# Rows loaded once and spread on the chip, a new order of loads, and halved steps around a layer norm

**Profile.** The page is one execution under the profiler, slowest core; times in us unless marked ns, Lnnn a source line. Parts: engine busy times, 40 slices in busy tenths (PEclk is TensorE's granted clock), DMA queues, the critical chain, the costliest instruction groups (busy, mean ns, idle before and its releaser), DMA issues.

```text
span 97.1 us, 2079 instructions; the slowest of 8 cores (94.9 to 97.1 us)
## 1 busy us (share of the span) xinstructions
PE 87.9 (90%) x830; PEld 65.7 (68%) x830; DVE 57.2 (59%) x154; ACT 32.9 (34%) x82; POOL 13.0 (13%) x37
## 2 busy tenths in 40 slices
PE   5898989988949989979999999999998999989970
PEld 2485738677836859479589959976873999435450
DVE  0755287513854470264559697178687996866960
ACT  5120385204450134996031321403006782205000
POOL 3775044030000023000000000000000900000000
PEclk9999999999999999999999999999999998888886
DMA  2999999999999999999999998100000000000001
GB/s 52 159 305 283 302 336 328 338 292 363 340 308 338 316 332 329 310 356 337 324 321 297 364 321 300 74 0 0 0 0 0 7 0 0 0 0 0 3 0 54
DMA packets 3753, 18.91 MB, mean 195 GB/s; under 512 B 544, under 2 KB 928, under 8 KB 2464
## 3 DMA queue, kind: packets, MB, share of 16 engines
q1 hardware_dynamic: 3600, 18.72, 60.6%
q10 hardware_dynamic: 144, 0.07, 0.2%
HBM read 18.65 MB, written 0.13 MB: 193 GB/s over the span
## 4 chain that ended last, share of the span: by engine, by line
PE 48%; DMA 32%; SPq 10%; DVE 5%; issue 2%; ACT 1%; DVEq 0%
DMA w_qkv_g<-in_w_qkv 32%; PE ps L305 23%; SPq L240 10%; PE ps L311 8%; PE ps L513 6%; PE ps L573 4%; PE ps L502 3%; PE ps L492 1%; PE ps L522 1%; PE ps L598 1%; DVE xg L974 1%; DVE stats L981 1%; DVE w_emb L972 1%; DVE xmod L857 1%; PE ps L452 0%
## 5 line engine op out<-in xcount | busy, mean ns | idle before, releaser
L311 PE MATMUL ps<-warm 128*128 128x512 bf16 x54 | 16.4, 444 | 1.1 <-POOL warm L249 1.1
L305 PE MATMUL ps<-xmT,w_qkv_g 128*128 128x128 f32 x128 | 15.2, 277 | 0.6 <-DMA w_qkv_g<-in_w_qkv 0.5
L305 PEld LDWEIGHTS ps<-xmT,w_qkv_g 128*128 128x128 f32 x128 | 14.7, 192 | 1.2 <-DMA w_qkv_g<-in_w_qkv 0.7
L311 PEld LDWEIGHTS ps<-warm 128*128 128x128 bf16 x54 | 5.8, 109 | 7.1 <-issue 4.8
L873 DVE TENSOR_TENSOR qh<-ps,pack 128x512 f32<-128x512 f32 x4 | 2.8, 692 | 8.3 <-PE ps L305 5.9
L305 PE MATMUL ps<-w_qkv_g,xmT 128*128 128x512 f32 x16 | 7.6, 599 | 0.0
L686 ACT ACTIVATE kh<-ps,pack 128x128 f32<-128x128 f32 x16 | 4.6, 368 | 8.2 <-PE ps L305 8.2
L305 PE MATMUL ps<-ada_w,cond_rep 128*128 128x256 f32 x24 | 6.2, 388 | 0.0
L294 POOL TENSOR_TENSOR xc<-mod,rows 128x256 f32<-128x256 f32 x1 | 1.4, 1376 | 33.6 <-DVE mod L822 33.6
L513 PE MATMUL ps<-w_out,aT 128*128 128x256 f32 x24 | 5.9, 388 | 0.0
L513 PEld LDWEIGHTS ps<-w_out,aT 128*128 128x128 f32 x24 | 4.4, 190 | 1.0 <-issue 0.5
(11 more groups left out here) (179 smaller groups left out, 150.2 us busy)
## 6 DMA issues: line engine op xcount, KB each, us to landing
w_qkv_g<-in_w_qkv SPq DMA_DIRECT2D x4, 1536.0 KB, 31.9
w_out<-in_w_out SPq DMA_DIRECT2D x2, 1024.0 KB, 34.4
w_ff<-in_w_ff SPq DMA_DIRECT2D x2, 1024.0 KB, 41.7
ada_w<-in_ada_w SPq DMA_DIRECT2D x3, 512.0 KB, 15.1
wgu<-in_w_gate_up SPq DMA_DIRECT2D x1, 1408.0 KB, 23.2
rows<-in_rows SPq DMA_DIRECT2D x1, 1280.0 KB, 14.1
w_qkv<-in_w_qkv SPq DMA_DIRECT2D x2, 384.0 KB, 6.8
w_qkv<-in_w_qkv SPq DMA_DIRECT2D x1, 768.0 KB, 8.8
```

The source lines that it names most:

```text
L305: last = mm(dst, w, m, start=(k == 0), stop=(k == len(pairs) - 1))
L311: mm(ps[:, b, :], warm[:, :], warm[:, :].unsqueeze(1).broadcast_to([P, 4, P]), start=True, stop=True)
```

**Old kernel.**

| what | before |
|---|---|
| median of 3 runs | 98.88 us (98.47 to 99.14) |
| the profiled execution's own time | 98.82 us |
| its span on the slowest core | 97.1 us |
| spans of the 8 cores | 94.9 to 97.1 us |
| TensorE busy | 87.9 us (90%) |
| VectorE, ScalarE, GpSimd busy | 57.2, 32.9, 13.0 us |
| bytes read, mean rate | 18.65 MB, 193 GB/s over the span |
| load of the rows | 1280 KB, 14.1 us to landing |
| chain that ended last | PE 48%, DMA 32%, SPq 10%, DVE 5% |

**Task.**

```python
x = x + attn(cond(x, c))                  # 256 wide, 32 sequences of 32, 16 heads
x = x + ffn(cond2(x, c))
# cond:  xn = rmsnorm(x) * (1 + scale) + shift; q, k, v = xn @ W_qkv; q, k normalised; o = attention
#        result o + o @ W_out
# attn:  q, k, v = x @ w_qkv.T + b_qkv; causal attention; result o @ w_out.T + b_out
# cond2: shift1, scale1, gate1, shift2, scale2, gate2 = split(c @ ada_w + ada_b)
#        x1 = ln(x) * (1 + scale1) + shift1;  attention with 16 heads of 128 (qkv_w: 256 x 6144)
#        x = x + gate1 * (attn_out @ out_w + out_b)
#        x2 = ln(x) * (1 + scale2) + shift2
#        x = x + gate2 * (gelu(x2 @ ffn_w1 + ffn_b1) @ ffn_w2 + ffn_b2)
# ffn:   h = rmsnorm(x) * norm_weight; weights rounded to -1, 0, 1 by the mean of |w|
#        (w_gate_up, w_down), activations rounded to 8 bits; relu(gate)^2 * up, then w_down
```

**Change tried.** The rows are loaded into one partition (in room that group 3's weights take later) and GpSimd spreads them over 128 partitions in three pieces; the load of group 3 waits for that and for the two products that end in `x1_made`. The keys' weights of both attentions have loads of their own, ahead of queries' and values'. Group 1's weights go ahead of the quantised part's, whose sums move to groups 1 and 2 on ScalarE. The products that bring `x` and `b_out` into the first layer norm's input stand earlier, and statistics, modulation, transposes and copies of both layer norms are cut in two. One of four value blocks goes from ScalarE to VectorE. Some `keep_warm` products are added, some left out. (`w_qkv1` and `w_qkv2` are laid out by keys, queries, values, and the host arranges the weights to match.)

```diff
-    "pack1": (P, N1), "pack3": (P, N3), "rows": (P, NR),
+    "pack1": (P, N1), "pack3": (P, N3), "rows": (1, NR),
...
+        row1 = w_qkv[NG - 1][0:1, :, :, :].rearrange("p k c n -> p (k c n)")[:, 0:NR]
+        b_out_row = part(row1, ATR, "b_out")
...
-        y2_ps = bank(0, cols=D)
+        y2_ps, y2_all = [bank(4, cols=P), bank(5, cols=P)], ps[:, 4:6, 0:P]
-        xmT_ps = {1: bank(4, cols=D), 2: bank(5, cols=D)}
+        xmT_ps = {1: [bank(6, cols=N), bank(7, cols=N)], 2: [bank(5, cols=N), bank(4, cols=N)]}
...
-            ("in_w_qkv1_k0", w_qkv1[:, 0, :], a["w_qkv1"][0]),
-            ("in_w_qkv1_k1", w_qkv1[:, 1, :], a["w_qkv1"][1]),
-            ("in_w_qkv2", w_qkv2[:, :, :], a["w_qkv2"]),
+            ("in_w_k1", w_qkv1[:, K1, :, :], a["w_k1"]),
+            ("in_w_qv1", w_qkv1[:, Q1:V1 + 1, :, :], a["w_qv1"]),
             ("in_w1_fold", w1_fold[:, :, :], a["w1_fold"]),
+            ("in_rows", row1[:, :], a["rows"]),
+            ("in_w_k2", w_qkv2[:, K1, :, :], a["w_k2"]),
             ("in_w1_apply", w1_apply[:, :, :], a["w1_apply"]),
+            ("in_w_qv2", w_qkv2[:, Q1:V1 + 1, :, :], a["w_qv2"]),
             ("in_ada0", ada_w[:, 0, :, :], a["ada_w"][0]),
-            ("in_rows", rows[:, :], a["rows"]),
             ("in_w_out2", w_out2[:, :, :], a["w_out2"]),
             ("in_pack3", pack3[:, :], a["pack3"]),
             ("in_ada1", ada_w[:, 1, :, :], a["ada_w"][1]),
             ("in_ada2", ada_w[:, 2, :, :], a["ada_w"][2]),
             ("in_w_qkv_g0", w_qkv[0][:, :, :, :], a["w_qkv"][0]),
+            ("in_w_qkv_g1", w_qkv[1][:, :, :, :], a["w_qkv"][1]),
             ("in_wgu", wgu[:, :, :], a["w_gate_up"]),
-            ("in_wdn", wdn[:, :, :], a["w_down"]),
-            ("in_w_qkv_g1", w_qkv[1][:, :, :, :], a["w_qkv"][1]),
             ("in_w_out0", w_out[:, 0:H // 2, :], a["w_out"][0]),
             ("in_w_qkv_g2", w_qkv[2][:, :, :, :], a["w_qkv"][2]),
+            ("in_wdn", wdn[:, :, :], a["w_down"]),
...
+                if name == "in_w_qkv_g3":
+                    sp.wait_ge(sem("rows_spread"), 3)
+                    sp.wait_ge(sem("x1_made"), 2)
                 sp.dma_start(dst, src).then_inc(sem(name), 16)
...
             loaded(pool, "in_rows")
+            for first, end in ((0, ADA), (ADA, 6 * D), (6 * D, NR)):
+                G.partition_broadcast(rows[:, first:end], row1[0:1, first:end], channels=P).then_inc(sem("rows_spread"), 1)
+            pool.wait_ge(sem("rows_spread"), 3)
             G.tensor_scalar(nw[:, :], norm_w, 1.0, None, ALU.mult).then_inc(sem("nw_kept"), 1)
...
-            keep_warm(5, 7)
+            keep_warm(7, 7)
...
             keep_warm(2, 7)
+            loaded(pe, "in_w_k1")
             for k in range(KD):
-                loaded(pe, f"in_w_qkv1_k{k}")
                 pe.wait_ge(sem("xn_made"), k + 1)
-                last = mm(k_ps, xn[:, k, :], w_qkv1[:, k, K_COLS], start=(k == 0), stop=(k == KD - 1))
+                last = mm(k_ps, xn[:, k, :], w_qkv1[:, K1, k, :], start=(k == 0), stop=(k == KD - 1))
             last.then_inc(sem("qk_made"), 1)
-            accumulate(q_ps, [(xn[:, k, :], w_qkv1[:, k, Q_COLS]) for k in range(KD)]).then_inc(sem("qk_made"), 1)
+            loaded(pe, "in_w_qv1")
+            accumulate(q_ps, [(xn[:, k, :], w_qkv1[:, Q1, k, :]) for k in range(KD)]).then_inc(sem("qk_made"), 1)
+            accumulate(v_ps[0], [(xn[:, k, :], w_qkv1[:, V1, k, :]) for k in range(KD)]).then_inc(sem("v_made1"), 1)
+
+            def ada(c, first, end):
+
                 loaded(pe, f"in_ada{c}")
-                return accumulate(gate2_ps if c == 2 and part else ada_ps[c][:, cols], [(cond_rep[:, k, :], ada_w[:, c, k, cols]) for k in range(KD)])
+                for q in range(first, end, 2 if (end - first) % 2 == 0 else 1):
+                    n = 2 * P if (end - first) % 2 == 0 else P
+                    cols = slice(q * P, q * P + n)
+                    dst = gate2_ps if c == 2 and q >= 2 else ada_ps[c][:, cols]
+                    last = accumulate(dst, [(cond_rep[:, k, :], ada_w[:, c, k, cols]) for k in range(KD)])
+                return last
...
-            ada(0, 0)
+            ada(0, 0, 1)
             turn(1)
-            keep_warm(1, 1)
-
+            ada(0, 1, 2)
...
+            loaded(pe, "in_w_qv2")
             pe.wait_ge(sem("o2T_kept"), 1)
                            ).then_inc(sem("q2T_made"), 1)
+            ada(0, 2, 3)
             pe.wait_ge(sem("qT_kept2"), 1)
             pe.wait_ge(sem("kT_kept2"), 2)
             scores(2)
-            accumulate(v_ps[1], [(o2T[:, k, :], w_qkv2[:, k, V_COLS]) for k in range(KD)]).then_inc(sem("v_made2"), 1)
-            ada(0, 1).then_inc(sem("mod_made0"), 1)
+            accumulate(v_ps[1], [(o2T[:, k, :], w_qkv2[:, V1, k, :]) for k in range(KD)]).then_inc(sem("v_made2"), 1)
+            ada(0, 3, 4).then_inc(sem("mod_made0"), 1)
+
+            loaded(pe, "in_rows")
+            pe.wait_ge(sem("shifted2"), 1)
+            for c in range(2):
+                mm(y2_ps[c], xT[:, c, :], ident[:, :], start=True, stop=False)
+                mm(y2_ps[c], ones[0:1, :], b_out_row[0:1, COLS[c]], start=False, stop=False)
             head_out(2)
-            ada(2, 0).then_inc(sem("mod_made_scale2"), 1)
+            ada(2, 0, 1)
             turn(2)
-
-            loaded(pe, "in_rows")
-            pe.wait_ge(sem("mod_kept0"), 1)
-            for k in range(KD):
-                mm(y2_ps[:, k * P:(k + 1) * P], xT[:, k, :], ident[:, :], start=(k == 0), stop=False)
-            mm(y2_ps, ones[0:1, :], b_out[0:1, :], start=False, stop=False)
+            ada(2, 1, 2).then_inc(sem("mod_made_scale2"), 1)
+
             loaded(pe, "in_w_out2")
             pe.wait_ge(sem("oT_kept2"), 1)
-            for r in range(KD):
-                last = mm(y2_ps, oT[:, r, :], w_out2[:, r, :], start=False, stop=(r == KD - 1))
-            last.then_inc(sem("x1_made"), 1)
+            for c in range(2):
+                for r in range(KD):
+                    last = mm(y2_ps[c], oT[:, r, :], w_out2[:, r, COLS[c]], start=False, stop=(r == KD - 1))
+                last.then_inc(sem("x1_made"), 1)
 
...
-                pe.wait_ge(sem(f"xmod_made{n}"), 1)
                 for k in range(KD):
-                    last = tr(xmT_ps[n][:, k * N:(k + 1) * N], xmod[:, k * P:(k + 1) * P], ident[:, :])
-                last.then_inc(sem(f"xmT_made{n}"), 1)
+                    pe.wait_ge(sem(f"xmod_made{n}"), k + 1)
+                    tr(xmT_ps[n][k], xmod[:, k * P:(k + 1) * P], ident[:, :]).then_inc(sem(f"xmT_made{n}"), 1)
...
-                    pe.wait_ge(sem("x1_kept"), 1)
-                project(g, 1, kh_ps[g % 2], "kh_made")
+                    pe.wait_ge(sem("mod_kept0"), 1)
+                if g == 0:
+
+                    for k in range(KD):
+                        pe.wait_ge(sem(f"xmT_kept1_{k}"), 1)
+                        for h in range(HG):
+                            last = mm(kh_ps[0][:, h * N:(h + 1) * N], w_qkv[0][:, k, 1, h * DH:(h + 1) * DH], xmT[:, k, :],
+                                      start=(k == 0 and h == 0), stop=(k == KD - 1 and h == HG - 1))
+                    last.then_inc(sem("kh_made"), 1)
+                else:
+                    project(g, 1, kh_ps[g % 2], "kh_made")
                 project(g, 0, qh_ps[g % 2], "qh_made")
...
-                    pe.wait_ge(sem("wmean_made"), 2)
+                else:
+
+                    pe.wait_ge(sem("x1_kept"), 1)
+                if g >= 2:
+                    pe.wait_ge(sem("wmean_made"), g - 1)
...
-            ada(1, 0)
-            ada(1, 1).then_inc(sem("mod_made1"), 1)
-
-            def sizes_spread():
-                pe.wait_ge(sem("wsum_made"), 3)
-                pe.wait_ge(sem("vh_kept"), 2)
-                mm(wsum_ps, ones[:, :], wsum[:, :], start=True, stop=True).then_inc(sem("wsum_spread"), 1)
+            ada(1, 0, 4).then_inc(sem("mod_made1"), 1)
+
+            def sizes_spread(j):
+                pe.wait_ge(sem("wsum_made"), (2, 3)[j])
+                pe.wait_ge(sem("vh_kept"), 2 + j)
+                cols = (slice(0, 2), slice(2, 3))[j]
+                mm(wsum_ps[:, cols], ones[:, :], wsum[:, cols], start=True, stop=True).then_inc(sem("wsum_spread"), 1)
 
             feature_major(1)
-            keep_warm(2, 7)
-            pe.wait_ge(sem("xmT_kept1"), 1)
             project_qk(0)
             project_v(0)
             head_scores(0)
             for g in range(1, NG):
-                if g == 2:
-                    sizes_spread()
+                if g >= 2:
+                    sizes_spread(g - 2)
                 project_qk(g)
...
             keep_warm(6, 7)
             feature_major(2)
-            keep_warm(2, 7)
             loaded(pe, "in_w_ff1")
-            pe.wait_ge(sem("xmT_kept2"), 1)
+
+            def forward(m, k):
+                return mm(hf_ps[m], w_ff1[:, k, m * P:(m + 1) * P], xmT[:, k, :], start=(k == 0), stop=(k == KD - 1))
+
```

(134 more changed lines are left out.)

25 lines of the change are left out of this document (4 added, 21 removed).

**Outcome.** Change in run time: -1.0%.

| what | before | changed |
|---|---|---|
| median of 15 runs each, taken together | 99.06 us (98.47 to 99.28) | 97.88 us (97.49 to 99.22) |
| ratio, with its 95% interval | | 0.990 (0.987 to 0.993) |
| span of the slowest core in the profiled execution | 97.1 us | 95.7 us |
| TensorE busy | 87.9 us (90%) | 87.7 us (92%) |
| instructions fetched by the queue that refills TensorE | 6 packets, 0.10 MB | 7 packets, 0.11 MB |

The change makes the kernel 1.2 us faster; 2.5 us were forecast.

The account below looks back on a forecast made before the run. It took small dependent steps between TensorE, VectorE and ScalarE to bound the first 42 us, then a nearly full TensorE; 0.7 + 0.5 + 0.3 + 0.6 + 0.4 + 0.3 - 0.3 = 2.5 us, giving 96.4 us, range 95.0 to 98.1.

Parts of the forecast that it names:

- run in that gap: TensorE's 1.3 us wait on ScalarE's value blocks shrinks, but the moved bias and identity products fill that gap: 0.3 us counted.
- The wait for group 1's weights: TensorE's stand before group 1: with 1,270 KB of rows off the queue and earlier weights, 0.7 us should go.
- Keys' weights landing alone: First projection: removes its 1.3 us of waits, but the queries' half lands no sooner; 0.5 us counted.
- two more warming products: At the start of the kernel: may cost 0.3 us, subtracted in the sum.
- Value blocks: TensorE's 1.3 us wait on ScalarE's value blocks shrinks, with moved products running in the gap; 0.3 us gain.
- Bias and identity products moved: Behind oT: clears 0.8 us between its end and the bias product's, partly filled by a piece of ada; 0.6 us gain.
- halved steps of the first norm: Halved statistics, modulation, transposes and copies let group 0 start earlier: 0.4 us gain.
- Second norm: The same halving of steps at the second layer norm: 0.3 us gain.
- Split size sums: They change where ScalarE works, not TensorE's order; nothing counted.
- GpSimd's spreads late: Spreads unfinished at VectorE's modulation bias (27.67 us); ending at 31 adds 3.3 us, total 99.7 us; slower by over 1%: 0.08.
- A microsecond won before should reach the end: After the first 42 us TensorE is nearly full, so time won earlier should shorten the whole kernel equally.

**Why the direction was right and the size was not.**

**The main cause.** The change shortens the chain by about 2.6 us in the median core and gives half of it back. 0.91 us of that goes to a place that no diff shows: TensorE stands still within the second attention's turn, after 14 of 16 small transposing products, because its next instructions have not come. The stop lies before record 699 of its stream (weight loads, products and waits, counted from 0) in all 8 cores, 0.36 to 1.18 us long. With 44 records more ahead, the stop moved to the products before the turn that make the attention's output (`head_out`) and was 0.98 to 2.91 us long; with 16 fewer it went from the turn, and the stage from `head_out` to VectorE's copy of the turned output (`oT`) fell from 3.31 to 2.25 us; and the kernel before, which has no stop, got two (0.72 to 2.37 us at record 443 and 1.23 to 2.33 us at 699) from 76 records of idle work. The place follows the count and nothing else that was tried. In the prediction this is the step that failed: it let the moved bias and identity products "run in that gap" and counted only the time that they fill there. That more records ahead of a dense stretch could leave TensorE without instructions stands nowhere in the sum, so this loss was put at nothing.

The stop can cost more than itself. In the profiled execution, core 6 had a granted clock of 0.5 for 3.4 us right behind its stop, and its stage from `oT` to group 0's first product took 5.50 us, where the other seven took 4.27. In 6 of the changed kernel's 15 runs the slowest core is one with core 6's mean granted clock, 0.982. These runs have no trace, so that the stop and the clock behind it set their time is likely, not shown.

In rows: the queue that refills TensorE moves 16 KB packets, seven in this kernel, and the records at which stops were seen are 256 apart. Taking record 504 as a mark, the packet for the stopped record starts about 4.1 us after it in both kernels (3.5 to 5.0), takes 0.9 to 1.6 us, and TensorE goes on 1.1 to 1.5 us after its end. Where TensorE does its 195 records from 504 to 699 in less time than these three together, it waits. In the kernel before, the same record came 3.1 to 4.7 us after the packet's end, 1.8 to 3.4 us later than its instructions could be there by this estimate. In all 54 stops of over 0.3 us, in six traces at either record, TensorE went on 0.9 to 1.6 us after the end of a packet. The Trainium skill ("Runtime: NRT & Kernel Launch", section "Instruction fetch mechanics") says that an engine's instructions are refilled in blocks of 16 KiB or 256 instructions by a queue of its sequencer; the packets and the spacing here agree. The same section of the Trainium skill calls the cost of crossing a block "mostly hidden"; here it was 0.36 to 1.18 us on the critical path of every core, so for a burst of small products the measurement decides against it.

**"The sum is 2.5 us", term by term.**

- *The wait for group 1's weights, 0.7 us.* Gone, but it was worth almost nothing to most cores. In the kernel before, TensorE stood still 0.55 us ahead of those products in only one of the 8 cores, the slowest, whose page had been read. One other core, only 0.1 us shorter in its span, lost less than 0.2 us there, and six had no such wait to lose.
- *Keys' weights landing alone, 0.5 us, less 0.3 us for two more warming products.* Measured together: 0.83 us (0.96 to the keys' product, 0.13 given back behind it). The sign of the second term was wrong. The kernel before with only the two warming products more won 0.75 us of that stage, and its time fell from 99.74 to 98.96 us, a rough sign only; the changed kernel without them took 5.92 us for the stage, against 6.04 before. What they do is seen in the rows: with five, TensorE stood still 0.65 to 1.72 us ahead of the products that sum the squares of x (`xsq`) in seven of 8 cores and the scale and shift products began at the low clock (3.05 us for 16, and full clock from 7.4 to 9.4 us after the start); with seven there is no gap or one of up to 0.3 us, and they take 2.32 us, with full clock from 4.5 to 7.1 us. The keys' weights by themselves bring about 0.1 us as far as the runs show; the first projection still waits 1.3 us in two pieces on core 0.
- *Value blocks, 0.3 us.* Measured 0.45 us up to the second `head_out`, together with the other edits of that stage; the wait on ScalarE has gone.
- *Bias and identity products moved, 0.6 us, and halved steps of the first norm, 0.4 us.* Together 1.0 forecast, 0.88 measured from `oT` to group 0's first product. The reading of the chain behind `oT` was right. What the step "moving them" left out is that they are now 16 more records ahead of the turn, nearly half of the 34 that brought the stop there.
- *Second norm, 0.3 us.* 0.38 us.
- *Split size sums, nothing.* The sums need a second spread over the partitions by TensorE. The rows show two such pairs, at 49.38 and 58.10 us (0.28 us each), for one before; the groups took 0.34 us longer. Counted from the first scores, the groups of both kernels run alike to the hundredth up to 17.71 us in the cores that had no wait for group 1. There the second pair stands; the products behind it start 0.14 us later, and the next scores 0.33 us later, in all 8 cores. VectorE's steps on the second sum stand between the two as well. So the place is shown; what either part is worth was not tested by itself.
- *The rival, GpSimd's spreads late.* It did not come: the spreads took 3.1 us, ended at 24.7 us and were needed at 27.2 us.

The sum that the runs give: 0.83 + 0.45 + 0.88 + 0.38 + 0.03 = 2.57 us won, 0.91 + 0.34 = 1.25 us lost, 1.32 us left; the measured medians differ by 1.18 us. "A microsecond won before should reach the end" held: but for the 0.34 us nothing behind group 0 became longer at the same clock. The steps that failed are that small products put into gaps cost nothing but the gap (0.91 us), that the split size sums cost nothing (0.34 us), and that the slowest core's wait is every core's (0.7 us counted, nothing in six cores). That the gains still come to the 2.5 us forecast is luck: the 0.7 us was hardly there, and the start brought 0.83 us where 0.2 was counted.

A rival for the lost half is the granted clock of 0.81 late in the program, which six cores of the changed kernel have in the profiled execution and two of the kernel before. It does not explain the difference there: the slowest core is at 0.81 in both, its part from the feed-forward on takes 22.3 us in both, and the spans differ by 1.4 us, near the 1.32 us of the stages. How often it came in the other runs of the kernel before is not known.

**What stays open.** That TensorE waits for its instructions is shown by where the stop goes when the count of records changes. Why the packet starts so late, some 4 us after record 504, and whether the weights' transfers, which keep core 0's DMA engines 97% busy from 28.0 to 31.3 us, lengthen it, was not tried. Whole times of the changed kernel and of the one with 16 records fewer were not taken on one chip, so the 1.1 us that the stop is worth is the difference of the stage, not of two kernels' times.

**What to carry to other kernels.**

A product in a gap is not free because the engine is idle there: each small product brings two records, and a burst of them far into the program can outrun the supply of instructions, as 195 records in some 6 us did here. In a profile this is a group of equal instructions that is split without a releaser ("x14", then "x2" after "issue"), at the same instruction in every core; adding or leaving out a few records ahead shows at once whether the place follows the count. Read a wait on all cores before you put it in a sum, and where a group of products at the start takes longer than the same products at the full clock (3.05 and 1.95 us here), look at what the engine did just before it.

**What was unexpected of the hardware.**

A short stop costs more than itself where the granted clock falls behind it. In the changed kernel this happened in core 6, whose stop was the longest. Busy time by stretch on that core (length, busy time of the five engines, granted clock, DMA share, GB/s):

```profile
20.00:29.00 9.00, 8.79 (x158) 7.63 (x157) 5.28 (x13) 3.06 (x8) 3.14 (x3) 1.00 1.01 327
30.30:33.70 3.40, 3.37 (x16) 3.21 (x16) 0.97 (x3) 0.00 (x0) 0.00 (x0) 0.55 0.98 263
36.00:48.00 12.00, 11.87 (x112) 9.74 (x112) 5.91 (x16) 6.17 (x15) 2.42 (x4) 1.00 0.99 323
```

After 9 us in which TensorE was busy 98% it stood still for 1.18 us, and then ran for 3.4 us at 0.55 in the mean although it was busy 99% of them. On another chip the same kernel showed this in four cores, with stops of 1.10 to 1.18 us, while three cores with stops of 0.91 to 1.10 us kept the full clock; the length of the stop alone does not tell the two apart. The Trainium skill ("TensorE: Matmul & The Clock Gate", section "Part 1: The HAM clock gate") names the two levels of 1.2 and 2.4 GHz, by the engine's activity; the levels are those of these rows, and the fall comes right behind a stop.

A third value, 0.81, stands in the traces too: in the changed kernel from about 78 us nearly to the end in six of 8 cores (the 8s at the end of the clock's line above), in the kernel before in two, and the part from the feed-forward on then takes 22.0 to 22.3 us in place of 20.5. The Trainium skill ("TensorE: Matmul & The Clock Gate", section "Part 1: The HAM clock gate") describes a third state of 13/16, that is 0.8125, which a peak-current limit sets for a whole die. The value agrees with the rows; that cores 4 and 5 had it and cores 6 and 7 of the same die had not does not, and no run here isolates its cause.
